# The odd chunk's state in the bank of y, both states behind the first block of gates

### What is the reference?

```
xn = layernorm(x)
z, xBC, dt = split(xn @ W_in.T)
xs, B, C = split(silu(causal_conv(xBC)))
# per chunk: decay, CB, y_intra = CB * decay * dt @ xs
states = sum_l exp(dA_cs[-1] - dA_cs[l]) * dt[l] * xs[l] (x) B[l]
# scan over chunks: new = prev * exp(dA_chunk) + states
y_inter = C * exp(dA_cs) @ prev_states
y = (y_intra + y_inter + xs * D) * silu(z)
y = y * rsqrt(mean(y * y) + eps) * norm_w
out = x + y @ W_out.T + down(silu(gate(xn)) * up(xn))    # gate, up, down with fp8-rounded weights
```

### What does the change do?

In the table of banks the odd states leave the bank of the output projection and alternate with y in y's bank: the odd state of block n now waits until y of block n-1 has been read, and the output projection of a block waits only for the one before it. In TensorE's program the call of `chunk_states(n)` moves from the head of the block to behind the first segment group and the first block of gates. The other engines' programs are the same.

```
--- before.py
+++ after.py
@@ -42,10 +42,9 @@
     [("conv_4", 0), ("xn_0", 1), ("z_0", 0), ("gu", 1), ("conv_5", 1), ("conv_2", 1), ("z_1", 1)]
     + [("seg", 4 * n + q) for n in range(8) for q in (0, 2)],
     [("conv_5", 0), ("xn_1", 1), ("dt", 1), ("z_3", 0), ("conv_0", 1), ("conv_3", 1), ("z_2", 1), ("cs", 1)]
-    + [("y", n) for n in range(8)],
-    [("conv_0", 0), ("conv_4", 1), ("conv_1", 1), ("z_0", 1), ("z_3", 1), ("csT", 1), ("s", 1)]
-    + [job for n in range(1, 8) for job in (("s", 2 * n + 1), ("out", n - 1)) if job != ("s", 7) and job != ("s", 15)]
-    + [("out", 7)],
+    + [job for n in range(8) for job in (("s", 2 * n + 1), ("y", n)) if job != ("s", 7) and job != ("s", 15)],
+    [("conv_0", 0), ("conv_4", 1), ("conv_1", 1), ("z_0", 1), ("z_3", 1), ("csT", 1)]
+    + [("out", n) for n in range(8)],
     [("conv_1", 0)] + [("gu", k) for k in range(0, 14, 2)] + [("gu", k) for k in range(14, 24)],
     [("conv_2", 0)] + [("down", h) for h in range(4)],
 ]
@@ -727,11 +726,11 @@
 
             for n in range(NN):
                 k = NP // 2 + 2 * n
-                chunk_states(n)
                 if n + 1 < NN:
                     segments(n + 1, 0)
                 if k + 2 < NP:
                     gate_up(k + 2)
+                chunk_states(n)
                 if n + 1 < NN:
                     segments(n + 1, 1)
                     if n + 1 == NT:
```

### What did one profiled run look like?

How to read it: one execution, slowest core, us unless ns; L and a number is a source line. 1 busy time by engine, 2 the same in 40 slices (tenths; PEclk the granted TensorE clock), 3 DMA queues, 4 the chain that set the end, 5 groups by cost and what they waited for, 6 DMA issues and landing times.

```text
span 205.4 us, 3976 instructions
## 1 busy us (share of the span) xinstructions
PE 166.4 (81%) x1546; PEld 129.1 (63%) x1546; DVE 142.5 (69%) x245; ACT 99.2 (48%) x199; POOL 77.1 (38%) x87
## 2 busy tenths in 40 slices
PE   0369195998189999993969989799999978959984
PEld 0257173876178898892557677577867746736653
DVE  0799999888988993614875566857678575485531
ACT  3328516399525676657356344462644734135110
POOL 3109678089321223523104235243455332123511
PEclk9999858799859999998587999999999996996999
DMA  6994210000000000000000000001000010000000
GB/s 194 398 394 154 103 58 0 5 19 15 5 0 3 0 0 0 3 0 19 8 5 6 9 0 19 21 2 34 8 19 16 3 33 6 26 0 3 27 29 26
DMA packets 7394, 8.56 MB, mean 42 GB/s; under 512 B 2912, under 2 KB 6048, under 8 KB 7376
## 3 DMA queue, kind: packets, MB, share of 16 engines
q1 hardware_dynamic: 7088, 8.00, 11.1%
q10 hardware_dynamic: 288, 0.32, 0.6%
HBM read 7.07 MB, written 1.25 MB: 40 GB/s over the span
## 4 chain that ended last, share of the span: by engine, by line
PE 58%; DVE 23%; ACT 5%; POOL 5%; issue 4%; DMA 2%; SPq 0%; DVEq 0%; ACTq 0%; POOLq 0%
PE bank L539 9%; PE bank L648 8%; PE bank L494 7%; PE bank L553 5%; PE bank L597 5%; PE bank L619 4%; PE bank L609 4%; PE bank L628 4%; DVE xbc L1065 4%; DVE state L1119 3%; DVE state L1123 3%; PE bank L586 3%; DVE dtA L1050 3%; PE bank L635 2%; DMA x_sb<-in_x 2%
## 5 line engine op out<-in xcount | busy, mean ns | idle before, releaser
L393 POOL TENSOR_TENSOR fuse_lo<-fuse,fuse_hi 128x256 fp32r<-128x256 f32 x24 | 17.6, 735 | 44.5 <-ACT fuse_hi L863 44.5
L1179 DVE TENSOR_TENSOR mix<-bank,btcb 128x512 f32<-128x512 f32 x32 | 21.3, 685 | 18.2 <-ACT bank L887 18.2
L1065 DVE SCALAR_TENSOR_TENSOR xbc<-bank,par,xbc 128x511 f32<-128x511 f32 (+2 forms) x36 | 25.9, 741 | 1.7 <-ACT xbc L803 1.1
L648 PE MATMUL bank<-woT,sz 128*128 128x256 f32 x64 | 17.5, 417 | 8.0 <-DVE state L1123 7.2
L648 PEld LDWEIGHTS bank<-woT,sz 128*128 128x128 f32 x64 | 12.0, 199 | 11.6 <-DVE state L1123 8.3
L539 PE MATMUL bank<-xn_hi,gate_q 128*128 128x256 f32 x48 | 15.2, 336 | 5.1 <-DVE fuse L1156 4.7
L494 PE MATMUL bank<-xn_hi,w_hi 128*128 128x512 f32 x44 | 17.2, 479 | 2.1 <-DVE xn_lo L1042 1.6
L880 ACT ACTIVATE xdiag<-xdt 64x256 f32<-64x256 f32 x28 | 11.6, 416 | 14.9 <-DVE xdt L1100 14.4
L894 ACT ACTIVATE square<-sz 128x512 f32<-128x512 f32 x8 | 5.0, 630 | 28.2 <-DVE sz L1189 28.2
L887 ACT ACTIVATE bank<-bank 128x512 f32<-128x512 f32 x32 | 17.9, 578 | 0.9 <-PE bank L586 0.7
L586 PE MATMUL bank<-at_l,at_s 76*128 76x128 bf16 x128 | 13.7, 240 | 5.5 <-DVE fuse L1156 3.4
(11 more groups left out here) (145 smaller groups left out, 428.7 us busy)
## 6 DMA issues: line engine op xcount, KB each, us to landing
x_sb<-in_x SPq DMA_DIRECT2D x4, 256.0 KB, 7.1
out<-x_sb SPq DMA_DIRECT2D x8, 128.0 KB, 1.7
xbc<-in_gate_w SPq DMA_DIRECT2D x1, 768.0 KB, 7.0
xbc<-in_up_w SPq DMA_DIRECT2D x1, 768.0 KB, 8.9
sz<-in_down_w SPq DMA_DIRECT2D x1, 768.0 KB, 11.5
at_s<-in_seg_s SPq DMA_DIRECT2D x2, 304.0 KB
at_l<-in_seg_l SPq DMA_DIRECT2D x2, 304.0 KB
mix<-in_w_x SPq DMA_DIRECT2D x1, 512.0 KB, 5.5
```

Source lines behind the costliest of these rows:

```text
L393: pool.tensor_tensor(fuse_lo[:, k % 3, :], fuse[:, k % 3, :], fuse_hi[:, k % 3, :].bitcast(F32), ALU.subtract).then_inc(lo_ready, 1)
L648: last = pe.matmul(to[:, 0:DIM], sz[:, b, m, t * P:(t + 1) * P], woT[:, m, :], start=(m == 0), stop=(m == NM - 1), skip_group_check=True)
L1065: dve.scalar_tensor_tensor(out=xbc[:, b, i, k:S], in0=src[:, 0:S - k], scalar=convw[:, i, TAPS - 1 - k:TAPS - k], in1=xbc[:, b, i, k:S], o ...
L1179: dve.tensor_tensor(mix[:, n % 2, GM * q:GM * (q + 1), :], bank_of("seg", 4 * n + q)[:, :].rearrange("p (g t) -> p g t", g=GM), cb.unsquee ...
```

### How fast was the old version?

| | |
|---|---|
| median of 3 runs | 206.39 us (205.81 to 206.68) |
| profiled execution | 207.12 us, span 205.4 us |
| TensorE matmul (PE) busy | 166.4 us (81%) |
| TensorE weight load (PEld) busy | 129.1 us (63%) |
| VectorE (DVE) busy | 142.5 us (69%) |
| ScalarE (ACT) busy | 99.2 us (48%) |
| GpSimd (POOL) busy | 77.1 us (38%) |
| chain that ended last | PE 58%, DVE 23%, ACT 5%, POOL 5%, issue 4%, DMA 2% |

### What happened to the run time?

The kernel now needs 5.1% more time.

The changed kernel takes 218.97 us (median of 4 runs, 215.70 to 220.72), the kernel before 206.10 us in the same comparison. The ratio is 1.051 (95% interval 1.044 to 1.059); it compares the two shorter runs, 215.70 and 217.51 us, while the profiled execution is one of the two longer ones, 220.43 us (span 218.7 us), so microseconds read from its trace lie above what the ratio counts. The forecast was 208.2 us.

The account below looks back on a forecast made before the run. The prediction took the VectorE chain behind the later states to delay TensorE: +2.4 us (second, third, fifth block), +1.2 (fourth), -1.7 (sixth, seventh), sum +1.9, giving 208.2 us, range 206.3 to 209.8.

Parts of the forecast that it names:

- Where the wait would go: TensorE's 7.2 us in five waits ahead of the output projection vanish; it waits at the third segment group for the mix tile.
- The sum from the second to the seventh block: Second, third and fifth block 2.4 us together, fourth 1.2, sixth and seventh give back 1.7: +1.9 us.
- pricing the longer idle stretch by its own length alone: Third block: VectorE's chain starts about 1.3 us later, 0.5 us slack at the end, so 0.8 us reaches the block's end.
- that wait as 1.5 us to win: Sixth block: states shift only 0.33 us, so most of its longest wait, 2.2 us, is given back, about 1.5 us.

### Why was the prediction wrong?

The main cause: the move of the two states behind the first block of gates lengthens one wait of TensorE in the second, third and fourth block, and behind that wait TensorE's granted clock falls to half (2.4 to 1.2 GHz) for some 7 us. In the profiled execution this cost 9.4 us in these three blocks. Filled with 1.5 us of products that nobody reads, the wait at the same place brought no fall: the clock stayed at 1.00, those blocks went from 17.45, 17.42 and 16.55 us to 14.31, 14.30 and 13.43, and the kernel from 218.97 to 212.16 us, or from 1.051 to 1.026 of the kernel before. By these ratios about half of the loss is the clock in the three blocks. With the first block put back as well the ratio is 1.014, so the first block is about a quarter, and the last quarter, some 2.9 us, is left over; the later states of the second to seventh block, for which the forecast had 1.9, are in it.

Point by point:

- Where the wait would go: right. The forecast said that the wait ahead of the output projection disappears and turns up at the third segment group, for the first mix tile. It did: from the second block on 7.2 us in five waits for the state before, 9.4 us in seven waits for the mix tiles after. For the third block the mix tile was to end 6.9 us behind the block's head (134.9 - 128.01); the segment group started at 7.06.
- The sum from the second to the seventh block: right in its total at the clock that the filled waits kept, and there in part by luck. The forecast was +0.8 us in the second, third and fifth block, +1.2 in the fourth, -1.5 in the sixth, -0.2 in the seventh, +1.9 together. With the waits filled the second to seventh block came out at +0.97, +0.97, +1.50, +0.76, -2.46 and +0.10, +1.84 together. The sixth gained 1.0 us more than forecast, as its granted clock, 0.88 before, came back to 1.00; this happens to balance the other blocks, of which four came out 0.2 to 0.3 us worse than forecast.
- The step that failed: pricing the longer idle stretch by its own length alone. The forecast carried TensorE's durations over from the kernel before, where these blocks ran at a clock of 1.00, while it made the idle stretch longer (in the third block 1.18 us before, 2.28 after). The half-speed stretch behind it, which the sum had at nothing, made the second, third and fourth block 3.1 us longer each. The profile before held the warning: its sixth and seventh block had a wait of 2.17 us each, ahead of the output projection, and their mean clock was 0.88 and 0.86, while the second to fifth, with waits of 1.18 us at most, kept 1.00. In the sixth the wait ended at 170.09 us, and from 171 to 175 the clock stood at 0.50 to 0.66. The forecast read that wait as 1.5 us to win, and not as a sign of what can follow such a wait here. The wait and one of these microseconds in the kernel before (timeline, then stretch):

```profile
170.09 2.62 PE L648 MATMUL bank<-woT,sz 128*128 128x256 f32 x8 [2.17 <-DVE state L1123]
...
172.00:173.00 1.00, 1.00 (x7) 0.64 (x5) 0.00 (x0) 0.95 (x3) 1.00 (x1) 0.50 0.00 0
```

- The step left out: the first block. The forecast began with the second, but the move acts in the first as well. Before, the first states were computed while VectorE was still busy with its mix tiles, and it copied them without a wait; after, they come behind gates and a segment group that run at half clock there, VectorE stands idle for 3.15 us, and the block takes 19.3 us instead of 16.2. With this block put back in order and bank (and the waits filled) the kernel went from 212.16 to 209.31 us. The late states are most of it: with the order alone and the old table of banks the block takes 18.7 us; the other 0.6 us go with the new table, by which the first odd state waits until ScalarE has read the sums for the decays out of y's bank.
- Added up on the profiled executions: 9.4 (clock, second to fourth block) + 3.1 (first block, where the mean clock fell from 0.75 to 0.63 as well) + 1.8 (what is left in the second to seventh) - 1.0 (the part ahead of the loop, whose order the change leaves as it was) = 13.3 us, the difference of the spans (218.7 - 205.4).
- The shared bank does not make the loss, but for the 0.6 us in the first block. With the new table of banks and the states left at the head (except in the first block) the kernel took 205.43 us against 206.41; with the move alone and the old table it took 217.48, 1.043 of the kernel before.

The Trainium skill, page "TensorE: Matmul & The Clock Gate", section "HAM oscillation — how this bites in real kernels", tells of a loop whose wait in each iteration throttles the clock anew, so that every iteration pays for it. This trace agrees in the repetition: the mean granted clock is 0.80, 0.80 and 0.79 in three blocks one after the other, each with its own wait of 1.4 to 2.3 us at the segment group. It differs in the wait, for which that section has about 3 to 5 us; and in the block after these three, behind 1.27 us, the clock held.

What stays open is why the clock falls behind some of these waits and not behind others. In the changed kernel it fell in the fourth block behind 1.38 us and held in the fifth behind 1.27; in the kernel with the move alone it fell in the second block and held in the third, with a wait of 2.54 us in each.

### What carries over to other kernels?

Before an order is changed so that a pause of TensorE gets longer, look at the granted clock behind the longest pauses that the profile already has: the cost of a pause can be the half-speed stretch behind it, here some 3 us a block for a pause that grew by about 1 us. When a producer is moved back, ask first whether its consumer was already waiting for it; VectorE was, 0.36 us in the third block, so nearly the whole move went into its chain (its update started 1.23 us later, for 1.32 us of work put ahead of the states). Go through the first turn of the loop by itself: the engines stand differently to each other there, and here it alone cost 3.1 us.

### What did the runs show of the hardware that was not expected?

- More work made the kernel faster. Six products of 128 columns, 1.5 us in each of three blocks, took 6.8 us off the median (218.97 to 212.16) and brought the ratio to the kernel before from 1.051 to 1.026.
- The fall lags the pause. In the third block TensorE is idle from 139.0 to 141.3 us and the granted clock is still 1.00 up to 142; it is 0.50 from 143 to 149, in a stretch in which TensorE is never idle.
- The time of the kernels with the longer pauses spreads, and their mean clock with it: 215.70 to 220.72 us with the change and 214.38 to 219.07 with the move alone, with mean clocks of 0.886 to 0.865 and 0.909 to 0.887, while the kernel with the waits filled stays within 210.86 to 212.55. An estimate of the time at half clock (span times twice what the mean clock lacks to 1.00) gives 49 and 52 us for the changed kernel's runs of 215.70 and 217.51 us, 59 for those of 220.43 and 220.72, and 34 to 42 with the waits filled.
